# Sixteen rounds of each stream in one passage of the loop, with the order of all engines searched anew

### What is the reference?

```python
tok = patches @ conv_w + conv_b                      # 196 patches per image
h = concatenate([cls, tok], axis=1) + pos_embed
for i in range(4):                                   # the tower
    y = layernorm(h, ln1_w[i], ln1_b[i])
    attn = softmax(einsum('bhnd,bhmd->bhnm', q, k) * scale)   # 8 heads of 16
    h = h + (o @ proj_w[i] + proj_b[i])
    y = gelu(layernorm(h, ln2_w[i], ln2_b[i]) @ fc1_w[i] + fc1_b[i])
    h = h + (y @ fc2_w[i] + fc2_b[i])
h = layernorm(h, norm_w, norm_b)
h = concatenate([cls_tok, h], axis=1)                # 198 tokens
h = h + retention(_layernorm(h))                     # one causal head with decay
h = h + moe0(_layernorm(h))                          # 8 experts, hidden 512, top 2
h = h + linear_attention(_layernorm(h))              # 4 heads with decay
h = h + moe1(_layernorm(h))                          # 8 experts, hidden 256, top 2
```

### What does the change do?

The rounds per passage go from 8 to 16, so that the loop's body holds the whole batch and is passed once. Nearly all third numbers of `TIMES` are new, a few of the durations in it moved by some nanoseconds, and `YIELD` and `AHEAD` are new. The operations of a round, their tiles and their semaphores are the same; the code that issues them is unchanged.

```diff
-ROUNDS = 8
+ROUNDS = 16
 ITERS = BATCH // (NB * NG * ROUNDS)
...
 TIMES = {
-    "attn": {"av": (0.88, 0.81, -5544.2), "exp": (0.498, 0.381, 715.6), "o_sum": (0.373, 0.271, 488.5),
-        "o_read": (0.336, 0.216, -4641.1), "o_scale": (0.358, 0.272, -2081.2), "proj": (0.602, 0.429,
+    "attn": {"av": (0.88, 0.81, -5009.6), "exp": (0.497, 0.381, 2495.5), "o_sum": (0.373, 0.271, -2411.2),
+        "o_read": (0.336, 0.216, -3912), "o_scale": (0.357, 0.272, -1730.4), "proj": (0.602, 0.429,
...
-YIELD = 0.226
-AHEAD = -14.8
+YIELD = 0.194
+AHEAD = 14.4
```

More of the change, by code:

```diff
@@ L139 @@
-    "tower_out": {"tower_out": (0.682, 0.622, -6983.1)},
+    "attn": {"av": (0.88, 0.81, -5009.6), "exp": (0.497, 0.381, 2495.5), "o_sum": (0.373, 0.271, -2411.2),
+        "o_read": (0.336, 0.216, -3912), "o_scale": (0.357, 0.272, -1730.4), "proj": (0.602, 0.429,
+        3775.3), "proj_add": (0.415, 0.331, 7662.7), "rsum": (0.771, 0.696, 9367.5), "st": (0.613,
+        0.542, -7132.8)},
+    "conv": {"conv": (2.817, 2.654, -6009.1), "zero": (0.127, 0.077, -955.5), "conv_h": (0.362, 0.302, 18)},
@@ new lines @@
+    "linear": {"av": (0.88, 0.81, 6317.4), "decay": (1.04, 0.964, -1071.6), "floor": (0.571, 0.486, -5335.7),
+        "k_scale": (0.57, 0.487, -5906.9), "norm": (0.831, 0.665, 2020), "o_read": (0.501, 0.401,
+        3489.3), "proj": (0.853, 0.69, -673.1), "proj_add": (0.56, 0.5, -4270.1), "q_scale": (0.56, 0.5,
+        -7050.4), "qk": (0.829, 0.665, -5965.4), "qk_square": (0.501, 0.381, -363.5), "rnorm": (1.189,
+        1.097, 2518.1), "st": (0.915, 0.743, 6340.3), "v": (1.037, 0.873, -8634.7), "v_read": (0.597,
+        0.497, -901.3)},
@@ new lines @@
+    "ln_full": {"center": (0.904, 0.72, -2561), "center_read": (0.892, 0.778, -8083.1), "rstd": (1.081, 1.111,
+        3105.4), "scale": (0.566, 0.506, -2097), "stat": (0.829, 0.665, 9145.2)},
+    "ln_h": {"rstd": (0.752, 0.667, -3615.7), "scale": (0.36, 0.277, -1543.2), "square": (0.368, 0.259,
+        -2429.7), "stat": (0.602, 0.432, 11603.7)},
+    "ln_z": {"rstd": (1.082, 0.994, -14577.5), "scale": (0.567, 0.507, 884.2), "square": (0.523, 0.423,
+        15248.8), "stat": (0.829, 0.665, -2247.6)},
@@ new lines @@
+    "mlp": {"fc1": (0.5, 0.402, -1657.2), "fc2": (0.499, 0.338, 4388.8), "fc2_add": (0.42, 0.333, -14992.6),
+        "gelu": (0.585, 0.489, 12570.1)},
+    "moe": {"acc": (0.571, 0.489, 3493.9), "ct_read": (0.474, 0.381, -5300.3), "down": (0.828, 0.665,
+        -20821.5), "gap_exp": (0.206, 0.112, 8770.5), "gate": (0.807, 0.662, 9535.5), "gateT": (0.505,
+        0.341, -7563.4), "gates": (1.9, 1.85, 13572.6), "hid_relu": (0.591, 0.474, 1088.6), "hid_tanh":
+        (0.591, 0.489, -362.9), "rows_out": (3.9, 0.5, 7260.1), "cb_load": (4.4, 0.5, 546.8), "x_load":
+        (12.5, 2.52, 8231.2), "columns": (2.86, 2.8, 5463.8), "term": (0.629, 0.538, -1652.6), "top":
+        (1.352, 1.382, -5007.2), "up": (0.828, 0.665, -6126.6)},
@@ new lines @@
+    "moe0_out": {"affine": (0.705, 0.608, 5306.7), "out_add": (0.572, 0.512, 5270.2), "rstd": (1.082, 1.112,
+        5277.3), "scale": (0.567, 0.507, 4738.6), "square": (0.532, 0.432, 12015.3), "stat": (0.933,
+        0.769, -376.3), "sum_z": (0.57, 0.51, 6894.8)},
+    "moe1_out": {"out_add": (0.57, 0.51, -16831.8), "out_read": (0.597, 0.497, -10418.8), "out_turn": (0.68,
+        0.517, 5040.5)},
+    "qkv": {"k_low": (0.626, 0.537, -16320.1), "k_read": (0.679, 0.564, -7802.6), "max": (0.968, 0.886,
+        -5782.8), "max_parts": (0.57, 0.401, -9319.9), "max_rows": (0.527, 0.363, -1102), "q_mask":
+        (0.67, 0.566, 545), "q_shift": (0.62, 0.538, -8276.5), "q_both": (0.629, 0.547, 4000.9), "qk":
+        (0.828, 0.665, 1006.4), "smax": (0.427, 0.356, 4245), "k_fix": (0.679, 0.659, -2102.3), "v":
+        (1.036, 0.966, 742.5), "v_read": (0.637, 0.477, -7323)},
@@ new lines @@
+    "retention": {"av": (1.507, 1.345, -7763.5), "exp": (0.742, 0.642, -3839.5), "max": (0.561, 0.487, -13067.2),
+        "max_parts": (0.389, 0.329, -44.8), "o_scale": (1.165, 1.094, 11040.3), "probsum": (1.504,
+        1.343, 6906.8), "q_read": (0.483, 0.381, -11187.3), "q_round": (0.367, 0.307, -7671.4), "qk":
+        (0.829, 0.665, -18025.7), "rsum": (1.018, 0.918, -13953.2), "smax": (0.51, 0.35, -14145.7),
+        "st": (1.463, 1.3, -1511.4), "v": (1.036, 0.872, -7000.7), "v_read": (0.571, 0.494, -1607)},
@@ L140 @@
+    "tower_out": {"tower_out": (0.684, 0.624, -6346.9)},
 }
```

### What did one profiled run look like?

One profiled execution on the slowest core, in us unless ns is written; L12 is line 12 of the kernel. 1 busy time (PEld: TensorE's weight loads), 2 busy tenths in 40 slices (PEclk: granted clock), 3 DMA queues, 4 the chain that ended last, 5 costly groups with the idle time before them and its releaser, 6 DMA issues. The chain is left out here.

```text
span 6906.9 us, 113635 instructions
## 1 busy us (share of the span) xinstructions
PE 6117.7 (89%) x41316; PEld 3916.4 (57%) x41316; DVE 3604.3 (52%) x8540; ACT 4816.9 (70%) x10026; POOL 549.2 (8%) x622
## 2 busy tenths in 40 slices
PE   7898988989889898898978989889898998989888
PEld 5555555555555555555555555555655555555554
DVE  5546355463654636456355463645636456364553
ACT  3857768587685866758658586675867758677685
POOL 1000010010101001010010100101001010010100
PEclk8999999999999999999989999999999999999999
DMA  4030030301203021030210302103030030300303
GB/s 95 6 61 4 22 47 8 60 3 33 36 15 54 1 40 29 17 52 1 50 19 15 54 1 40 29 18 51 1 52 17 20 49 1 62 7 20 49 7 62
DMA packets 190284, 209.12 MB, mean 30 GB/s; under 512 B 16692, under 2 KB 188352, under 8 KB 189088
## 3 DMA queue, kind: packets, MB, share of 16 engines
q1 hardware_dynamic: 176704, 195.26, 15.9%
q10 hardware_dynamic: 13024, 6.49, 0.4%
HBM read 194.39 MB, written 7.30 MB: 29 GB/s over the span
## 5 line engine op out<-in xcount | busy, mean ns | idle before, releaser
L1104 ACT ACTIVATE workA<-psA,vec 128x396 f32<-128x396 f32 x768 | 445.6, 590 | 542.3 <-PE psA L965 539.1
L1104 ACT ACTIVATE workB<-psB,vec 128x396 f32<-128x396 f32 x768 | 444.8, 590 | 433.5 <-PE psB L965 428.2
L980 PE MATMUL psA<-workA,w 128*128 128x396 f32 x1536 | 644.3, 507 | 11.0 <-DVE q_bfA L1273 11.0
L980 PE MATMUL psB<-workB,w 128*128 128x396 f32 x1536 | 640.2, 506 | 0.0
L1055 ACT ACTIVATE workB<-psB 99x396 f32<-99x396 f32 x1024 | 459.1, 507 | 93.0 <-PE psB L846 83.5
L1171 DVE TENSOR_REDUCE negmB<-psB 99x4 f32<-99x788 f32 x512 | 486.6, 970 | 17.3 <-PE psB L821 17.2
L1171 DVE TENSOR_REDUCE negmA<-psA 99x4 f32<-99x788 f32 x512 | 489.7, 970 | 11.1 <-PE psA L821 11.1
L1055 ACT ACTIVATE workA<-psA 99x396 f32<-99x396 f32 x1024 | 457.8, 504 | 31.2 <-PE psA L846 30.7
L965 PE MATMUL psA<-workA,w 128*128 128x396 f32 x1024 | 431.3, 506 | 15.2 <-ACT workA L1104 14.2
L965 PE MATMUL psB<-workB,w 128*128 128x396 f32 x1024 | 426.6, 501 | 18.7 <-ACT workB L1104 18.7
L980 PEld LDWEIGHTS psB<-workB,w 128*128 128x128 f32 x1536 | 287.1, 191 | 208.2 <-issue 11.6
(11 more groups left out here) (363 smaller groups left out, 12587.7 us busy)
## 6 DMA issues: line engine op xcount, KB each, us to landing
arenaA<-in_x SPq DMA_DIRECT2D x204, 189.0 KB, 10.1
arenaB<-in_x SPq DMA_DIRECT2D x204, 189.0 KB, 9.9
qB<-gate_rows SPq DMA_DIRECT2D x128, 198.0 KB, 3.1
gate_rowsB<-gate_rows SPq DMA_DIRECT2D x128, 198.0 KB, 3.8
qA<-gate_rows SPq DMA_DIRECT2D x128, 198.0 KB, 3.5
gate_rowsA<-gate_rows SPq DMA_DIRECT2D x128, 198.0 KB, 3.5
w<-in_m_w SPq DMA_DIRECT2D x2, 2048.0 KB, 13.9
out<-workB ACTq DMA_DIRECT2D x16, 198.0 KB
```

The lines of the kernel that those rows point to most:

```text
L980: pe.matmul(bank(G, 2 + e % 2), w2[n][:, i, :], G.hid[:, i % 4, :], start=(f == 0), stop=(f == ft - 1)).then_inc(S["down"], 1)
L1104: act.activation(G.hid[:, i % 4, :], bank(G, i % 2), ACT.Gelu_apprx_tanh if n == 0 else ACT.Relu, bias=v("m0_b1" if n == 0 else "m1_b1", i ...
```

### How fast was the old version?

| what | us |
|---|---|
| time before, median of 3 runs | 6913.05 (6911.37 to 6920.68) |
| the profiled execution, its own time | 6908.62 |
| span of the profiled execution | 6906.9 |
| TensorE matmul (PE) busy | 6117.7 (89%) |
| ScalarE (ACT) busy | 4816.9 (70%) |
| TensorE weight load (PEld) busy | 3916.4 (57%) |
| VectorE (DVE) busy | 3604.3 (52%) |
| GpSimd (POOL) busy | 549.2 (8%) |

### What did the forecast say?

TensorE was taken to bound the kernel. From 6913 us, 27 for the seam and 8 for the new order inside the rounds were subtracted, giving 6878 us, range 6835 to 6915.

### Faster or slower?

The edit hardly moved the run time (+0.28%).

The change makes the kernel slower: 6929.26 us as the median of nine runs, against 6911.37 for the kernel before in as many; the ratio is 1.0028, with a 95% interval of 1.0018 to 1.0039. The seam is gone as forecast, and more than its price comes back inside the rounds.

The account below looks back on a forecast made before the run.

Parts of the forecast that it names:

- The seam: Break between the two passages, wholly on the path that sets the end; removing it was to gain 27 us.
- two ways to the size: Price of the break between passages: about 25 us by round lengths, 28 us by missing full-speed matmul work; 27 taken.
- Nothing is added by the longer passage: Whole kernel: no operation, byte or instruction added; the same stream is issued once instead of half of it twice.
- The new order: Order inside every round: can't be read from the profile; leaning to 8 us of gain over sixteen rounds.
- The way to the other side: Inside rounds: order searched over twice the length fits worse, 51 us in all, ending at 6937; slower by over 0.2%: 0.12.
- the 0.99 of the steady stretch: Granted TensorE clock in the steady stretch, where matmuls are busy 1067.85 of 1200 us.

### Why was the prediction wrong?

- **The seam.** Forecast: removing the break between the two passages gains 27 us, all on the path to the end. Right in kind, somewhat small. With the old order carried on over sixteen rounds in one passage the kernel took 0.9951 of its time before, 35 us less; going from two passages to one with the new order gained 31. The forecast had two ways to the size. One used a round length of 424.7 us that contained each passage's first round, in which the trailing stream falls in behind the leading one; steady rounds take about 423.6, the two passages start 3422.7 us apart, and 3422.7 - 8 x 423.6 = 34. The other counted the missing matmul work up to 3540 us only: in the 60 us after that, the kernel before held 49.20 us of matmuls at a clock of 0.94, which is 46.2 at full clock, where the same stretch of a steady round (4381 to 4441 us) held 51.1.
- **Nothing is added by the longer passage.** Right: PE has 41316 matmul instructions as before, and the old order in one long passage showed no cost of the length.
- **The new order.** Forecast: it can't be read from the profile, leaning to 8 us of gain. This is the step that failed; no row stood behind the sign of that term. In one passage the new order is 53 us slower than the old one, in two passages 50, and that is more than the seam gives back. Rounds take 426.7 us instead of 422.9.
- **The way to the other side** was priced at 51 us, for an order that fits each round less well. The size came out right by luck, as the mechanism was another: in the two profiled executions of one passage PE's idle time is 771.3 us with the new order and 764.0 with the old one, 7.3 us more. The rest is busy time: the same matmuls take 52.7 us longer.
- **The main cause** is TensorE's clock. After the change the granted clock is 0.982 over the span, which is (1 - 0.982) x 6931.3 = 125 us taken away; the old order in one passage has 0.989 and (1 - 0.989) x 6871.3 = 76. The 49 us between them (the clock is rounded to 0.001, which is 7 us of the span) cover the 52.7 us of longer matmuls, and those are most of the 60.0 us between these two executions. The clock falls to half behind short pauses in which both streams wait at once, 1.27 and 0.71 us at one place of the round, 1.31 and 1.50 at another. After the change it fell there in 13 and in 9 of 16 rounds; in the old order in one passage, in one round at each. When useless matmuls filled these pauses, no fall was left there, the granted clock rose to 0.988 and the kernel became 23 us faster, about half of what had been expected. The forecast saw the clock only around the seam, and took the 0.99 of the steady stretch as given.
- **What the new order does to the clock** isn't that it has longer pauses at these two places: they are equal within 0.02 us in both orders. When 1.78 us of useless matmuls were put into each round at a place without a pause, which is 28 us in all, the new order lost only 5 us, and its clock rose from 0.982 to 0.987 in the profiled execution. The old one kept its pauses with the same delay, but its clock went from 0.989 to 0.985, with a fall at the first place in fifteen rounds instead of one; that pair ran on two chips, and one execution of each was profiled. So the moment at which a pause comes seems to decide as well. The Trainium skill, "TensorE: Matmul & The Clock Gate", section "What's actually happening", says that the clock follows how busy the engine has lately been, and that this watch runs on by itself rather than starting with the kernel, so that the point at which the clock rises depends on where in it the first matmul lands. The traces agree in that the moment counts: in one execution after the change, behind 1.27 and 0.71 us of pauses in the third round and 1.28 and 0.72 us in the thirteenth, the same projections took 4.62 us and 2.93 us.
- **Left open:** why the new order's pauses come at bad moments so often. Its granted clock was 0.979 to 0.984 in all 13 executions without added matmuls, in one passage and in two, so it is no accident of one execution; but neither shifting the start of the kernel alone nor taking the pauses out by another order was tried. Which entry of the new table does it isn't known either; besides the biases, about a quarter of its durations moved, nearly all by under 30 ns, but one by 203 (the score matmul of the linear attention).

### What carries over to other kernels?

Where single rounds of equal work can be cut out of a trace, compare their busy and idle times: if idle time is constant and busy time moves with the granted clock, then neither waits nor work explain the difference. An order found against a table of durations has to be judged with the clock in mind, since behind pauses of a microsecond in which all streams wait at once the next matmuls can take longer: here 4.62 us instead of 2.93, behind 1.98 us of pauses. Filling such pauses with useless matmuls is a quick test, and the same kind of matmuls at a place without a pause is its control: here the control alone brought back much of the clock. And when a change has two parts, make both halves: here one gained 0.5% and the other lost 0.75%, and the sum hid both.

### What was not expected of the hardware?

Rounds can come to rest at a length and repeat it. The old order in one passage took 423.2 or 423.3 us in thirteen rounds running, with one stretch of low clock at the same place in each. With the 1.78 us of delay, in the execution that was profiled on another chip, it settled at 426.7, which is 3.4 us more; the new order with that delay got only 5 us slower as a whole, for 28 us of added work. The new order without a delay didn't settle: its rounds took 424.0 to 431.0 us after the first. And the kernel before, unchanged and on one chip, took from 6899.89 us at a granted clock of 0.987 to 6924.79 at 0.984. So a few small matmuls a round, or nothing at all, can move a kernel like this by some tenths of a per cent for no reason that its work shows.
